# A two-block MetaFormer kernel: another place for the expert bias b2, and another order of clips in the tail

**Profile.** The page is one execution under the profiler, slowest core; times in us unless marked ns, Lnnn a source line. Parts: engine busy times, 40 slices in busy tenths (PEclk is TensorE's granted clock), DMA queues, the critical chain, the costliest instruction groups (busy, mean ns, idle before and its releaser), DMA issues.

```text
span 806.0 us, 17726 instructions
## 1 busy us (share of the span) xinstructions
PE 775.2 (96%) x6421; PEld 737.9 (92%) x6421; DVE 672.8 (83%) x1755; ACT 544.9 (68%) x1425; POOL 168.7 (21%) x136
## 2 busy tenths in 40 slices
PE   9899999999999999999999999999999999999792
PEld 4699989999999999999999999989999999999782
DVE  6677888888889888888988889888888989873877
ACT  4457576767769495776949678585866849576560
POOL 4201131312131211312123131211312131120212
PEclk9799999999999999999999999999999999999996
DMA  6000000000000000000000010000000000000004
GB/s 148 1 1 2 1 16 2 16 1 17 1 17 2 16 2 1 16 2 16 16 17 16 2 31 2 17 18 13 21 2 22 11 17 17 2 16 2 16 2 105
DMA packets 29427, 12.88 MB, mean 16 GB/s; under 512 B 28726, under 2 KB 29209, under 8 KB 29338
## 3 DMA queue, kind: packets, MB, share of 16 engines
q1 hardware_dynamic: 29338, 11.71, 6.2%
HBM read 6.89 MB, written 4.82 MB: 15 GB/s over the span
## 4 chain that ended last, share of the span: by engine, by line
PE 82%; DVE 9%; ACT 5%; issue 2%; POOL 1%; DMA 0%; ACTq 0%; DVEq 0%; POOLq 0%
PE yp L595 27%; PE hp L509 9%; PE hp L510 7%; PE hp L511 7%; PE aux L547 5%; PE aux L516 5%; PE aux L522 5%; PE aux L500 3%; PE yp L590 2%; PE aux L541 2%; PE aux L542 2%; ACT xn L928 1%; PE aux L763 1%; PE aux L762 1%; PE aux L528 1%
## 5 line engine op out<-in xcount | busy, mean ns | idle before, releaser
L595 PE MATMUL yp<-w2s,h 128*112 128x96 f32 x2688 | 322.9, 260 | 0.0
L858 ACT ACTIVATE h<-hp 128x448 f32<-128x448 f32 (+1 forms) x384 | 193.7, 505 | 186.6 <-PE hp L511 185.9
L595 PEld LDWEIGHTS yp<-w2s,h 128*112 128x112 f32 x2688 | 308.0, 178 | 3.5
L1537 POOL TENSOR_TENSOR ln_rstd<-ln_var,minus_half 112x7 f32<-112x7 f32 x63 | 111.6, 1771 | 420.1 <-DVE ln_var L1121 420.1
L509 PE MATMUL hp<-uh,w1h 97*128 97x448 f32 (+1 forms) x384 | 164.2, 427 | 0.0
L510 PE MATMUL hp<-ul,w1h 97*128 97x448 f32 (+1 forms) x384 | 131.8, 343 | 0.0
L511 PE MATMUL hp<-uh,w1l 97*128 97x448 f32 (+1 forms) x384 | 131.4, 342 | 0.0
L1146 DVE SCALAR_TENSOR_TENSOR conv<-xpad,taps,conv 96x784 f32<-96x784 f32 x124 | 127.6, 1029 | 3.3
L869 ACT ACTIVATE part<-yp,gates 112x96 f32<-112x96 f32 x448 | 117.5, 352 | 0.0
L1225 DVE TENSOR_TENSOR tok<-tok,part 112x384 f32<-112x384 f32 (+1 forms) x128 | 70.3, 549 | 48.1 <-ACT part L869 45.3
L511 PEld LDWEIGHTS hp<-uh,w1l 97*128 97x128 f32 x384 | 72.7, 189 | 3.3
(11 more groups left out here) (187 smaller groups left out, 1212.7 us busy)
## 6 DMA issues: line engine op xcount, KB each, us to landing
tok<-in_x_dram SPq DMA_DIRECT2D x16, 294.0 KB, 3.1
out_dram<-y SPq DMA_DIRECT2D x12, 294.0 KB, 2.9
out_dram<-u SPq DMA_DIRECT2D x2, 294.0 KB, 3.3
w_raw<-in_L_ffn_w_dram SPq DMA_DIRECT2D x1, 576.0 KB
w2s<-in_L_ffn_w_dram SPq DMA_DIRECT2D x1, 576.0 KB, 6.7
kst<-in_const_dram SPq DMA_DIRECT2D x1, 531.0 KB, 4.3
out_dram<-x SPq DMA_DIRECT2D x1, 294.0 KB, 2.9
out_dram<-xn SPq DMA_DIRECT2D x1, 294.0 KB, 3.0
```

The source lines that it names most:

```text
L595: last = mm(yp[seg % 2][0:TP, i * CH:(i + 1) * CH], hbuf[k % 4][:, i * TP:(i + 1) * TP], w2s[:, e, c, :], start=False, stop=(c == HCH - 1) ...
L858: nc.scalar.activation(hbuf[k % 4][:, 0:wd], hp[k % 3][:, 0:wd], ACT.Gelu).then_inc(gelu_done, 1)
L1537: gp.tensor_tensor(rstd[k][:, :], var[k][:, :], minus_half[:, :], ALU.pow).then_inc(rstd_ready[k], 1)
```

**Starting point.**

- median of three runs: 809.22 us (808.01 to 810.61)
- profiled execution: its time, its span: 807.89 us, 806.0 us
- busy in the span: PE, DVE, ACT, POOL: 96%, 83%, 68%, 21%
- 600 to 650 us: PE, DVE, ACT busy, PE clock: 49.88, 44.34, 34.14 us of 50, 1.00
- 765 to 806 us (tail): PE, DVE, ACT busy, PE clock: 24.15, 30.09, 14.40 us of 41, 0.83
- b2 products (L590): 128, 45.7 us by their records
- one output clip of the tail on DVE (L1440): 0.50 us, three of them

**Computes.**

```python
# block 0: top 2 of 4 experts
scores = einsum('bsd,de->bse', t, gate_w) + gate_b
masked = softmax(scores) * top2_mask;  masked /= masked.sum(-1) + 1e-9
h = gelu(einsum('bsd,edh->ebsh', t, w1) + b1)
y = einsum('ebsh,ehd->ebsd', h, w2) + b2[:, None, None, :]
out = einsum('bse,ebsd->bsd', masked, y)
# block 1: after each product, per group of 3 images
gamma = max(abs(ag))
xq = clip(ag * 128 / (gamma + 1e-5), -128 + 1e-5, 128 - 1e-5)
```

**Change tried.** b2 is no longer a product per segment. GpSimd puts the gates of an image (7 tiles x 4 experts = 28 columns) three times into `gstack` (high part, low part, high part; strips of 32 columns), TensorE transposes it once, VectorE copies it to `gatesT`, and two products per image with a block-diagonal b2 (`b2d`, high, high, low) give the weighed bias of all tokens of a half, which VectorE adds to the tokens. These stand at the end of the image's own step. In the tail, the clips of `hq` are made one block at a time, the output clips move from VectorE to GpSimd, the last third norm is applied by ScalarE, and TensorE's order is changed.

```diff
@@ sync: loads @@
-            for row in (0, LOW_ROW):
-                sp.dma_start(b2_raw[row:row + 1, :, :], b2.rearrange("(o e) d -> o e d", o=1)).then_inc(bias_loaded, 16)
+            for copy in range(3):
+                for t in range(TILES):
+                    row = copy * STACK + t * EXPERTS
+                    sp.dma_start(b2_raw[row:row + EXPERTS, t, :], b2).then_inc(bias_loaded, 16)
@@ tensor @@
+            def gates_to_rows(n, col):
+                pe.wait_ge(gstack_steps, 2 * n + 2)
+                nc.tensor.transpose(aux[1][0:CH, col:col + TP], gstack[:, :], ident[0:TP, 0:TP]).then_inc(gatesT_ready, 1)
+            def expert_bias(n, h, q):
+                t0, t1 = HALF[h]
+                if h == 0:
+                    pe.wait_ge(bias_split, 2)
+                    pe.wait_ge(gatesT_copied, n + 1)
+                mm(aux[q][0:TP, 0:(t1 - t0) * CH], gatesT[:, :],
+                   b2d[:, t0:t1, :].rearrange("k t c -> k (t c)"), start=True, stop=True).then_inc(bias_ready, 1)
...
-                        if c == 0:
-                            mm(yp[seg % 2][0:TP, 0:tiles * CH].rearrange("p (t c) -> p t c", c=CH), pick[:, :],
-                               b2s[:, e, :].unsqueeze(1).to_broadcast([128, tiles, CH]), start=True, stop=False,
-                               skip_group_check=True)
                         for i in range(tiles):
                             last = mm(yp[seg % 2][0:TP, i * CH:(i + 1) * CH], hbuf[k % 4][:, i * TP:(i + 1) * TP],
-                                      w2s[:, e, c, :], start=False, stop=(c == HCH - 1), skip_group_check=True)
+                                      w2s[:, e, c, :], start=(c == 0 and i == 0), stop=(c == HCH - 1),
+                                      skip_group_check=True)
...
                 chunks(1, 2)
                 if doing_a:
+                    if steady or n >= 1:
+                        pe.wait_ge(bias_added, 2 * n)
                     pe.wait_ge(ln_done[1], 2 * a + 2)
                     to_channels(xn1, 1, aux[2], xn1T_ready)
...
                 chunks(19, 20)
...
+                    if doing_m:
+                        gates_to_rows(n, 128)
                     gw = gws[:, :, :].rearrange("k s e -> k (s e)")
...
                 chunks(21, 22)
                 if doing_c and doing_m:
                     pe.wait_ge(y1_copied, 2 * HCH * d + 4)
                     binary_hidden(2, 1, aux[2])
+                if doing_m and doing_a:
+                    pe.wait_ge(gate_steps, GATE_DONE * a + GATE_READ)
+                    expert_bias(n, 0, 1)
...
                 chunks(22, 23)
+                if doing_m and doing_a:
+                    if doing_c:
+                        pe.wait_ge(y1_copied, 2 * HCH * d + 6)
+                    elif doing_b:
+                        pe.wait_ge(num_ready, 2 * b + 2)
+                        pe.wait_ge(x3_steps, X3_DONE * b + X3_DONE)
+                    expert_bias(n, 1, 2)
                 chunks(23, 24)
@@ tensor, tail @@
-                pe.wait_ge(h2_ready, f + 1)
-                pe.wait_ge(part_ready, SEGS * IMAGES - 1)
-                out_tiles(hq, 0, 0, 1, yp[0])
                 pe.wait_ge(y1_copied, copied)
                 pe.wait_ge(u2l_ready, 2 * d + 2)
                 for c, h, bank in last_hidden:
                     binary_hidden(c, h, bank)
-                out_tiles(hq, 0, 1, 4, yp[0])
                 pe.wait_ge(part_ready, SEGS * IMAGES)
-                out_tiles(hq, 1, 0, 3, yp[1])
+                last_out(hq, yp, 0)
+                spread_maxima(0, 128, GROUPS, aux[0][:, 384:512])
                 pe.wait_ge(ln_done[3], b + 1)
                 pe.wait_ge(y1_copied, copied + 3)
                 window_rows(xn3, 0, aux[2], box, boxs_ready)
                 window_rows(xn3, 1, hp[1], box, boxs_ready)
-                spread_maxima(0, 128, GROUPS, aux[0][:, 384:512])
...
-                last_out(0)
                 pe.wait_ge(gall_ready[0], GROUPS)
                 spread_maxima(1, TP, GROUPS - 1, aux[0][0:TP, 384:384 + TP])
+                last_out(y1[0], last_banks[0], HCH)
@@ scalar, tail @@
+                act.wait_ge(last_gelu, HCH)
                 for q, (c, h, bank) in enumerate(last_hidden):
...
+                act.wait_ge(rstd_ready[3], b + 2)
+                for t in range(TILES):
+                    last = nc.scalar.activation(xn3[:, t, :], tok[b % GROUP][:, t, :], ACT.Identity,
+                                                bias=shift[3][:, t:t + 1], scale=rstd[3][:, t:t + 1])
+                last.then_inc(ln_done[3], 1)
@@ vector @@
+                if seg == SEGS - 1:
+                    dve.wait_ge(bias_added, 2 * img + 2)
                 dve.wait_ge(part_ready, SEGS * img + seg + 1)
...
+            def copy_gates_rows(n, col):
+                dve.wait_ge(gatesT_ready, n + 1)
+                v.tensor_copy(gatesT[:, :], aux[1][0:CH, col:col + TP]).then_inc(gatesT_copied, 1)
+            def add_bias(n, slot, h, q):
+                t0, t1 = HALF[h]
+                dve.wait_ge(seg_added, SEGS * n + SEGS // 2 + (SEGS // 2 - 1) * h)
+                dve.wait_ge(bias_ready, 2 * n + h + 1)
+                v.tensor_tensor(tok[slot][:, t0:t1, :], tok[slot][:, t0:t1, :],
+                                aux[q][0:TP, 0:(t1 - t0) * CH].rearrange("p (t c) -> p t c", c=CH),
+                                ALU.add).then_inc(bias_added, 1)
...
+                if doing_a and doing_m:
+                    dve.wait_ge(score_ready, a + 1)
+                    copy_gates_rows(n, 128)
                 if doing_a:
                     gate(a, sa)
                 if doing_m:
                     add_expert(n, j, 6)
+                    for group, i in out_images(n, j, g, steady):
+                        if i < GROUP - 1:
+                            out_shared(group, i)
+                if doing_m and doing_a:
+                    add_bias(n, j, 0, 1)
+                    add_bias(n, j, 1, 2)
...
@@ vector, tail @@
-                ln_stats(3, tok[b % GROUP], b)
-                ln_centre(3, tok[b % GROUP], xn3, b)
-                for q in range(3):
-                    y1_max_last(q)
-                ln_apply(3, xn3, b)
-                for q in range(3, 6):
+                ln_stats(3, tok[b % GROUP], b, on_act=True)
+                for c in range(HCH):
+                    last_clip(hq, 0, c)
+                for q in range(6):
                     y1_max_last(q)
...
-                out_clip(0)
                 last_clips(2)
-                out_clip(1)
-                out_clip(2)
                 window_ratio(b, (0, 1))
@@ gpsimd @@
+            def stack_gates(img, slot, first):
+                high = gstack[:, :].rearrange("p (s c) -> p s c", c=STACK)[:, 0::2, 0:GATE_COLS].bitcast(F32R)
+                both = [TP, 2, GATE_COLS]
+                if not first:
+                    pool.wait_ge(gatesT_ready, img)
+                gp.tensor_tensor(high, gates[slot][:, :].unsqueeze(1).to_broadcast(both),
+                                 ones[:, :].unsqueeze(1).to_broadcast(both), ALU.mult).then_inc(gstack_steps, 1)
+                pool.wait_ge(gstack_steps, 2 * img + 1)
+                gp.tensor_tensor(gstack[:, STACK:STACK + GATE_COLS].bitcast(F32R), gates[slot][:, :], gstack[:, 0:GATE_COLS],
+                                 ALU.subtract).then_inc(gstack_steps, 1)
...
+                if doing_m and not is_last(n, steady):
+                    pool.wait_ge(gate_steps, GATE_DONE * n + GATE_DONE)
+                    stack_gates(n, j, not steady and n == 0)
@@ gpsimd, tail @@
-                    hold(out_steps, GROUP * (GROUPS - 2) + i + 1)
+                    hold(y2_scaled, (GROUP - 1) * (GROUPS - 2) + i + 1)
+                    gp.tensor_scalar(y2[i][:, :, :], y2[i][:, :, :], CLIP, -CLIP, ALU.min, ALU.max).then_inc(last_clipped, 1)
+                    pool.wait_ge(last_clipped, i + 1)
                     gp.tensor_tensor(y2[i][:, :, :], y2[i][:, :, :], tokens[i][:, :, :], ALU.add).then_inc(out_done[i], 1)
```

More of the change, by code:

```diff
@@ L125 @@
 GATE_COLS = TILES * EXPERTS
-LOW_ROW = 32
+STACK = 32
 LN_VAR = 4
@@ L167, in metaformer @@
         w2s = sb("w2s", [128, EXPERTS, HCH, CH])
-        b2_raw = sb("b2_raw", [128, EXPERTS, CH])
-        b2s = sb("b2s", [128, EXPERTS, CH], F32R)
-        pick = sb("pick", [128, TP], F32R)
+        b2_raw = sb("b2_raw", [CH, TILES, CH])
+        b2d = sb("b2d", [CH, TILES, CH], F32R)
         fw1_raw = sb("fw1_raw", [128, HCH, CH])
@@ L196, in metaformer @@
         gt = [gates[i][:, :].rearrange("p (t e) -> p t e", e=EXPERTS) for i in range(GROUP)]
+        gstack = sb("gstack", [TP, CH])
+        ones = sb("ones", [TP, GATE_COLS])
+        gatesT = sb("gatesT", [CH, TP], F32R)
         hbuf = [sb(f"h{i}", [128, 448]) for i in range(4)]
@@ L306, in metaformer @@
         bias_split = sem("bias_split")
+        gstack_steps = sem("gstack_steps")
+        gatesT_ready = sem("gatesT_ready")
```

(95 more changed lines are left out.)

31 lines of the change are left out of this document (7 added, 24 removed).

**After the run.** The edit saved 0.87% of the run time.

| | before | after |
|---|---|---|
| median | 808.62 us (4 runs) | 801.75 us (801.33 to 801.97, 4 runs) |
| ratio, 95% interval | | 0.9913 (0.9901 to 0.9926) |
| span of the profiled execution | 806.0 us | 800.0 us |
| start of step 15's expert work (first w1 product of image 15's third hidden block) | 713.78 us | 710.57 us |
| from there to the end | 92.2 us | 89.4 us |

The kernel is 6.9 us faster, 0.87%. The forecast was 795 us with a range of 788 to 803 us: the direction and the range held, the gain is half of the one forecast. In the profiled executions 3.2 us of the gain had come by the start of step 15's expert work, the other 2.8 us behind it.

What follows compares the result with a forecast made beforehand. The prediction took TensorE to bound the steady steps. From 809.2 us it took a net -15 us for b2 (22 removed, 7 added), +5 us new waits and -4 us tail, giving 795 us, range 788 to 803 us.

Steps and rivals of the forecast that it cites:

- Bound: Steady steps: TensorE, busy 99% and more, sets the pace; what leaves its queue leaves the time, barring new waits.
- Removed: TensorE, steady steps: eight b2 products per image go, 128 at 0.17 us on average, 22 us saved.
- Added on TensorE: Per image: two products (0.34 us) and one transpose (0.1 us) are added on TensorE, 7 us in all.
- New waits: Steady steps: VectorE's added work delays third-norm statistics and chunk 5's window products; 0.3 us per image, +5 us.
- The feared case: Step ends: VectorE becomes pacer, its 1.2 us per image lands on TensorE; +19 us, 813 us; slower given 0.07.
- The last step: Last step: gets bias adds of its own, counted inside the tail's -4 us without a separate size.
- Tail: After the loop: hq clipped in pieces, output clips and last-norm work leave VectorE; -4 us, last step's adds included.

**Why the prediction was right in direction and put the gain in the wrong place.**

The main cause of the measured 6.9 us is the tail, and in it the order of two small products on TensorE that spread a group's maximum over the partitions. With the old b2 products and all the rest of the change the kernel takes 802.33 us (ratio to before 0.9929, 0.9906 to 0.9952), with the whole change 801.75 us (0.9913, 0.9901 to 0.9926). With the old b2 products and these two products put back where they stood it takes 808.14 us (0.9996, 0.9981 to 1.0011). The new path for b2 gave 2.3 us up to the last step's expert work (712.9 to 710.6 us) and took 2.6 us from there on (86.8 to 89.4 us): about zero. The profiled executions, cut at the start of step 15's expert work:

| kernel | up to there | from there to the end |
|---|---|---|
| before | 713.8 us | 92.2 us |
| the whole change | 710.6 us | 89.4 us |
| old b2 products, rest of the change | 712.9 us | 86.8 us |
| the same, the two products late | 713.2 us | 91.4 us |
| the whole change, b2 left out | 703.7 us | 86.6 us |
| the whole change, last image's bias left out | 710.7 us | 85.7 us |

- **Bound: TensorE sets the pace, so what leaves its queue leaves the time.** This step failed. Leaving b2 out altogether frees 1.24 us of TensorE per step, but shortens the median step by 0.75 us only; over the kernel it is worth 9.4 us (802.33 to 792.88 us), not the 20 us of products that went. TensorE was busy for 99%, but ScalarE's list from the end of one step to chunk 4 of the next, 9.6 us without a gap in most steps and 11.2 us where an output is scaled, was as long as TensorE's work beside it: the wait for u, the scaled norm in front of the second block's products, which ScalarE writes at the end of that list, was 0.17 us at 437 us into the kernel before, and 0.44 us at that place once b2 was gone. A share of 99% says that an engine has no gaps, not that the others are far behind.
- **Removed: 22 us for 128 products of 0.17 us.** Nearly right as TensorE's own time: 4 x 0.18 and 4 x 0.13 us per step, 0.155 us each, 20 us in all. Taken as time of the kernel it was twice what it is worth.
- **Added on TensorE: 7 us, for two products and a transpose per image.** Right: 0.10, 0.18 and 0.13 us, 0.41 us per image, 6.6 us.
- **New waits: 0.3 us per image, 5 us, from VectorE at the third norm's window products.** Too small, and in the main on another engine. The waits that came with the removal are 0.51 us per step: in chunk 5, for ScalarE's scaling of u, and in chunk 10, for VectorE's convolution. With ScalarE spared 1.85 us per image the wait for u vanished and the kernel took 798.35 us (-3.4 us); with VectorE's adds and copy made thin it took 799.08 us (-2.7 us), with the wait for u as it was. The wait that was named did come, but in few steps: in step 8 TensorE waited 0.23 us for the third norm, and not at all with VectorE's new work made thin. The feared case, VectorE as the pacer of every step with 19 us of waits, did not come.
- **The last step: "gets adds of its own", without a price of its own in the tail's -4 us.** It cost 2.5 us: with the last image's bias left out the kernel took 799.20 us. In the last step TensorE waited 1.08 and 0.54 us behind VectorE's adds, where it waits 0.55 us and not at all without them. Later it was granted half the clock for 6.8 us, and 21 products took 7.11 instead of 4.34 us. The Trainium skill, "TensorE: Matmul & The Clock Gate", section "What's actually happening", says that the throttled state is the default and activity releases it, with 1.2 and 2.4 GHz as the two levels; both are seen here, with 0.53 granted from 760 to 765 us and 1.00 from 755 to 760 us. That the two waits caused the longer stretch is not shown: half the clock was granted for 3.4 us in the same place of the kernel before and of the kernel with b2 left out, and not at all there with the old b2 products.
- **Tail: -4 us, by clipping hq, from which 21 output products of the tail are made, in pieces and by work that leaves VectorE.** The size was near, the mechanism was not. In the changed kernel the stretch from step 15's expert work to the end became 2.8 us shorter, the last image's adds included; with the old b2 products it became 5.4 us shorter. The wait for hq went from 3.2 to 2.8 us. The prediction did not name the order of the products at all. In the kernel before, VectorE stood idle 1.76 and 3.39 us for two products of 0.4 us, which stood behind 7 window products and behind 21 output products; a scale, and the work behind it on ScalarE and VectorE, hangs on each. Put early, each maximum was read back 2.3 and 4.0 us sooner than with the same tail and the two products late.
- **Order of the output clips in the loop: nothing.** The prediction had no term for it. With the clip of an output image put ahead of the y1 maxima on VectorE, and the old b2 products, steps 8 and 14 became 0.65 and 0.67 us shorter: VectorE's add of the last expert took 0.46 us, where it had taken 1.61 and 1.63 us beside an add of GpSimd, and the third norm was ready before TensorE asked for it. With the new b2 path steps 8 and 14 are no shorter than that (47.20 and 47.38 us against 47.09 and 47.16 us).

That the time fell into the range was in part luck and in part the range's width: the gain was half of the one forecast. Counted by cause, two misses of opposite sign stand in it: the b2 path, forecast at -10 us, was worth about nothing, and the rest of the change was 2 to 3 us better than its 4 us (5.7 us by the ratio, 7.2 us by the medians). Counted by place, as the prediction did with the last image's adds in the tail, nearly the whole miss is the loop: 3.2 us instead of 10, against 2.8 us instead of 4 at the end.

What stays open. The new b2 path costs 8.9 us (792.88 to 801.75 us), 9.7 us in the two profiled executions. The median step explains 0.27 us of it per step, about 4 us, and the end behind the start of step 15's expert work 2.8 us. The rest lies in a few steps: steps 8 and 14 cost 1.2 us more than the median step, steps 0 and 1 together 1 us more, and step 11, the first behind the end of the loop, 1.1 us more. There TensorE waited 2.3 us, which the profile puts down to a gelu, and 1.2 us in the kernel without b2; what makes that wait longer was not tried. The order of the two products was not moved alone in the kernel before either, so what it is worth without the other edits of the tail, and what each of those is worth, is not measured.

**What to carry to other kernels.**

Before a saving on the fullest engine is counted, look at the second list that runs beside it between the same two meeting points: here ScalarE's 11.2 us matched TensorE's stretch to 0.2 us, so 0.51 of the 1.24 us per step that left TensorE came back as waits. In a tail, follow the scalar that everything hangs on (maximum, spread, scale), and put its one small product ahead of every bulk product that does not need it: with the rest of the new tail in place, two products of 0.4 us put back late cost 5.8 us (802.33 to 808.14 us; 5.4 us by the ratios), in the profiled executions 1.6 us of it through a stretch at half clock. The last step of a pipeline deserves its own sum, as one image of sixteen paid 2.5 of 8.9 us here.

**What the runs showed of the hardware.**

The granted clock of the tail differs from kernel to kernel and from run to run. In the profiled executions a stretch at half of it stood at the start of the tail, some 50 us behind the start of step 15's expert work: 3.4 us in the kernel before and in the one with b2 left out, 6.8 us in the changed one, and none with the old b2 products or with the last image's bias left out. In the ten runs with the two products put back, a mean clock over the kernel of 0.986 to 0.988 came with 805.4 to 806.8 us, and one of 0.979 to 0.985 with 807.3 to 810.5 us. The time of one kernel thus spread by 5 us, the longer times at the lower clock, without a change in its work. Where in the kernel the clock was lower in the runs that were not profiled is not seen. In steps 8 and 14 an add on VectorE took 1.61 and 1.63 us beside an add of GpSimd on the same number of partitions, and 0.46 us each when GpSimd's add was over before it began.
